# Experts' second product by channels over whole chunks, with a turn back to rows

**Profile.** One profiled execution on the slowest core, in us unless ns is written; L12 is line 12 of the kernel. 1 busy time (PEld: TensorE's weight loads), 2 busy tenths in 40 slices (PEclk: granted clock), 3 DMA queues, 4 the chain that ended last, 5 costly groups with the idle time before them and its releaser, 6 DMA issues.

```text
span 576.9 us, 9207 instructions
## 1 busy us (share of the span) xinstructions
PE 413.4 (72%) x2804; PEld 321.5 (56%) x2804; DVE 332.5 (58%) x1464; ACT 274.7 (48%) x610; POOL 278.5 (48%) x316
## 2 busy tenths in 40 slices
PE   3787768878878787885866040079999999997054
PEld 2553746766566584763736030038877888777043
DVE  2483888998898889989875521013332332242273
ACT  3445676777756778574644130033344334342033
POOL 6020212216757657676866776704446544565200
PEclk9956696795958769688555555579999999999565
DMA  4037790010131101011000000030333133210597
GB/s 134 3 129 285 276 382 2 36 40 9 53 125 38 39 11 48 20 40 39 28 22 7 8 10 5 0 138 27 121 116 108 54 115 114 79 38 32 208 397 291
DMA packets 23691, 52.32 MB, mean 91 GB/s; under 512 B 6585, under 2 KB 11787, under 8 KB 23648
## 3 DMA queue, kind: packets, MB, share of 16 engines
q1 hardware_dynamic: 15840, 36.92, 17.8%
q0 software_dynamic: 6656, 10.69, 5.7%
q10 hardware_dynamic: 1152, 4.19, 1.8%
HBM read 23.12 MB, written 31.88 MB: 95 GB/s over the span
## 4 chain that ended last, share of the span: by engine, by line
PE 37%; DVE 18%; POOL 13%; issue 11%; DMA 7%; ACT 6%; SPq 6%; POOLq 0%; ACTq 0%; DVEq 0%
POOL slots L517 10%; PE fb L945 6%; PE misc L956 6%; PE md L945 6%; PE gx L956 6%; SPq L441 5%; DMA out<-xfT 3%; PE md L868 2%; PE md L874 2%; PE fa L932 2%; DVE yn L1128 2%; PE fb L840 2%; DVE T L1113 1%; PE gx L902 1%; DMA slots<-xr,slot 1%
## 5 line engine op out<-in xcount | busy, mean ns | idle before, releaser
L517 POOL DMA_INDIRECT slots<-xr,slot x128 | 130.3, 1018 | 41.1 <-issue 41.1
L590 POOL DMA_INDIRECT pair<-yo,dest x80 | 78.7, 984 | 86.0 <-DVE yo L1318 65.1
L731 ACT ACTIVATE he<-fb,b1c 128x512 f32<-128x512 f32 (+1 forms) x48 | 29.2, 616 | 115.3 <-PE fb L945 115.3
L956 PEld LDWEIGHTS gx<-w,he 128*128 128x128 f32 x320 | 37.6, 192 | 4.0 <-issue 3.6
L956 PEld LDWEIGHTS misc<-w,he 128*128 128x128 f32 x320 | 37.5, 192 | 3.6 <-issue 3.1
L945 PE MATMUL fb<-gT,w 128*128 128x512 f32 (+1 forms) x96 | 39.4, 534 | 0.0
L945 PE MATMUL md<-gT,w 128*128 128x512 f32 (+1 forms) x96 | 38.3, 521 | 0.0
L956 PE MATMUL misc<-w,he 128*128 128x128 f32 x320 | 37.7, 275 | 0.0
L956 PE MATMUL gx<-w,he 128*128 128x128 f32 x320 | 37.7, 275 | 0.0
L508 POOL TENSOR_TENSOR rrs<-rvar,mhalf 128x8 f32<-128x8 f32 x8 | 13.2, 1644 | 49.7 <-DVE rvar L1068 49.7
L932 PE MATMUL fa<-ident,g 128*128 128x128 f32 x80 | 13.4, 288 | 33.0 <-DMA g<-slots 33.0
(11 more groups left out here) (223 smaller groups left out, 1003.4 us busy)
## 6 DMA issues: line engine op xcount, KB each, us to landing
pair<-zero SPq DMA_DIRECT2D x16, 512.0 KB, 6.8
slots<-empty SPq DMA_DIRECT2D x8, 660.0 KB, 7.8
g<-slots SPq DMA_DIRECT2D x8, 660.0 KB, 5.5
xin<-in_x SPq DMA_DIRECT2D x8, 512.0 KB, 3.8
w<-in_w SPq DMA_DIRECT2D x16, 256.0 KB, 3.5
slots<-xr,slot POOLq DMA_INDIRECT x128, 2.3
out<-xin ACTq DMA_DIRECT2D x4, 512.0 KB, 4.8
out<-xfT ACTq DMA_DIRECT2D x4, 512.0 KB, 4.9
```

Of the source, the lines that this page charges most:

```text
L517: pool.indirect_dma_start(out=slots_d.ap(), out_offset=bass.IndirectOffsetOnAxis(ap=slot[b % 2][:, k, j:j + 1], axis=0), in_=xr[b % 2][:, ...
L590: pool.indirect_dma_start(out=pair_d.ap(), out_offset=bass.IndirectOffsetOnAxis(ap=dest[par][:, t:t + 1], axis=0), in_=yo[par][:, t, :], i ...
L731: act.activation(he[q % 2][:, f, 0:n], first_ps[f][:, 0:n], ACT.Gelu, bias=b1c[:, bass.ds((2 * i + par) * FC + f, 1)]).then_inc(s["gelu_do ...
L956: last = pe.matmul(second_ps[q % 2][:, t * P:(t + 1) * P], he[q % 2][:, f, t * P:(t + 1) * P], w2[par][:, f, :], start=(f == 0), stop=(f = ...
```

**Old kernel.**

- time, median of 3 (range): 584.45 us (583.11 to 587.62)
- the profiled execution: 578.83 us, span 576.9 us
- busy: PE, PEld: 413.4 us (72%), 321.5 us (56%)
- busy: DVE, ACT, POOL: 332.5 us (58%), 274.7 us (48%), 278.5 us (48%)
- chain that ended last, by engine: PE 37%, DVE 18%, POOL 13%, issue 11%, DMA 7%
- mean granted TensorE clock: 0.773

**Task.**

```python
def _L1_ffn_ref(x, gate_w, w1, b1, w2, b2):
    B, T, D = (4, 2048, 128)
    E, K, F = (8, 2, 512)
    C = math.ceil(1.25 * N / E)
    ...
    buf = jnp.zeros((E, C + 1, Dx), x.dtype).at[flat_e, pos_safe].set(xf[token_ids])
    expert_in = buf[:, :C]
    h = jax.nn.gelu(jnp.einsum('ecd,edf->ecf', expert_in, w1) + b1[:, None, :], approximate=False)
    expert_out = jnp.einsum('ecf,efd->ecd', h, w2) + b2[:, None, :]
    gathered = expert_out[flat_e, jnp.minimum(pos_safe, C - 1)]
    w = (topk_vals.reshape(N * K) * keep).astype(x.dtype)
    out = (gathered * w[:, None]).reshape(N, K, Dx).sum(axis=1)
```

**Modification.** The second product takes w2 as weights and the hidden values of a whole chunk as the moving side, so it comes out by channels. ScalarE evicts it with the bias added, TensorE turns it back tile by tile, and DVE multiplies the turned rows by the slots' weights. Both PSUM buffers of the second product now serve one role each. The input rows of a chunk are turned two chunks ahead, after the second product, and stand between it and the turn back. The bias is loaded by channels (1024 single values) behind the image loads instead of broadcast at the start, and the slot weights are worked out in a place of their own.

```diff
-        second_ps = [gx, misc]
+        outT_ps, outrow_ps = gx, misc
...
-            (b2r[:].rearrange("p e c -> p (e c)"), A["b2"].partition_broadcast(P)),
...
+            sp.dma_start(b2c[:], A["b2"].rearrange("(e c) -> c e", e=E),
+                         allow_slow_non_contiguous=True).then_inc(s["b2_in"], 16)
...
+            def save_out(i, q):
+
+                par, c = q // len(CHUNKS), q % len(CHUNKS)
+                n = (CHUNKS[c][1] - CHUNKS[c][0]) * P
+                at = QS * i + q
+                wait_alone(act, "m2_done", at + 1)
+                used(act, "out_turned", at)
+                act.activation(outT[:, 0:n], outT_ps[:, 0:n], ACT.Identity,
+                               bias=b2c[:, bass.ds(2 * i + par, 1)]).then_inc(s["outT_saved"], 1)
+
+            def experts(i):
+                for q in range(QS):
+                    gelus(i, q)
+                    if q > 0:
+                        save_out(i, q - 1)
+                    elif not isinstance(i, int) or i > 0:
+                        save_out(i - 1, QS - 1)
...
             def second_product(i, q):
                 par, c = q // len(CHUNKS), q % len(CHUNKS)
+                n = (CHUNKS[c][1] - CHUNKS[c][0]) * P
                 at = QS * i + q
                 wait_alone(pe, "gelu_done", FC * (at + 1))
-                used(pe, "y_ready", at - 1)
-                t0, t1 = CHUNKS[c]
-                for t in range(t1 - t0):
-                    for f in range(FC):
-                        last = pe.matmul(second_ps[q % 2][:, t * P:(t + 1) * P], he[q % 2][:, f, t * P:(t + 1) * P],
-                                         w2[par][:, f, :], start=(f == 0), stop=(f == FC - 1))
+                used(pe, "outT_saved", at)
+                for f in range(FC):
+                    last = pe.matmul(outT_ps[:, 0:n], w2[par][:, f, :], he[q % 2][:, f, 0:n],
+                                     start=(f == 0), stop=(f == FC - 1))
                 last.then_inc(s["m2_done"], 1)
+
+            def turn_out(i, q):
+
+                c = q % len(CHUNKS)
+                at = QS * i + q
+                wait_alone(pe, "outT_saved", at + 1)
+                used(pe, "y_ready", at)
+                for t in range(CHUNKS[c][1] - CHUNKS[c][0]):
+                    last = pe.transpose(outrow_ps[:, t * P:(t + 1) * P], outT[:, t * P:(t + 1) * P], ident[:])
+                last.then_inc(s["out_turned"], 1)
 
             def experts(i):
                 for q in range(QS):
-                    if q + 1 < QS:
-                        turn_rows(i, q + 1)
-                    elif not isinstance(i, int) or i < E // 2 - 1:
-                        turn_rows(i + 1, 0)
                     first_product(i, q)
                     if q > 0:
                         second_product(i, q - 1)
                     elif not isinstance(i, int) or i > 0:
                         second_product(i - 1, QS - 1)
+                    if q + 2 < QS:
+                        turn_rows(i, q + 2)
+                    elif not isinstance(i, int) or i < E // 2 - 1:
+                        turn_rows(i + 1, q + 2 - QS)
+                    if q > 0:
+                        turn_out(i, q - 1)
+                    elif not isinstance(i, int) or i > 0:
+                        turn_out(i - 1, QS - 1)
...
             def weigh(i, q):
...
-                wait_alone(dve, "m2_done", QS * i + q + 1)
-                bias = b2r[:, bass.ds(2 * i + par, 1), :].to_broadcast([P, t1 - t0, P])
-                link(dve.tensor_tensor(rows, second_ps[q % 2][:, 0:(t1 - t0) * P].rearrange("p (t c) -> p t c", c=P),
-                                       bias, ALU.add))
-                dve.tensor_tensor(rows, rows, bc(wsl[par][:, t0:t1].unsqueeze(2), [P, t1 - t0, P]), ALU.mult
+                at = QS * i + q
+                wait_alone(dve, "out_turned", at + 1)
+                dve.tensor_tensor(yo[par][:, t0:t1, :], outrow_ps[:, 0:(t1 - t0) * P].rearrange("p (t c) -> p t c", c=P),
+                                  bc(wsl[par][:, t0:t1].unsqueeze(2), [P, t1 - t0, P]), ALU.mult
                                   ).then_inc(s["y_ready"], 1)
```

More of the change, by code:

```diff
@@ L135 @@
 }
-EXPERT_LINKS, SUM_LINKS = 5, 1
+EXPERT_LINKS, SUM_LINKS = 2, 1
 def image_order(engine):
@@ L233, in bass_metaformer @@
         b1c = sb("b1c", [P, E * FC])
-        b2r = sb("b2r", [P, E, P])
+        b2c = sb("b2c", [P, E])
+        outT = sb("outT", [P, 512])
         w1 = [sb(f"w1_{i}", [P, F]) for i in range(2)]
@@ L371, in bass_metaformer @@
               "gT_saved m1_done gelu_done m2_done y_ready dest_ready y_sent0 y_sent1 yl_loaded0 yl_loaded1 "
-              "yl_loaded2 yl_loaded3 o_ready o_turned oT_saved stored0 stored1 vec_chain stood")
+              "yl_loaded2 yl_loaded3 o_ready o_turned oT_saved stored0 stored1 vec_chain stood b2_in outT_saved out_turned")
         def used(eng, name, value):
@@ L722, in _, with gelus @@
                 STAGES[stage](step, b)
[L724 to L728, removed]
-                    for f in range(FC):
[L730 to L734, removed]
+            QS = 2 * len(CHUNKS)
+            def gelus(i, q):
+                par, c = q // len(CHUNKS), q % len(CHUNKS)
+                n = (CHUNKS[c][1] - CHUNKS[c][0]) * P
+                at = QS * i + q
+                for f in range(FC):
+                    wait_alone(act, "m1_done", FC * at + f + 1)
+                    act.activation(he[q % 2][:, f, 0:n], first_ps[f][:, 0:n], ACT.Gelu,
+                                   bias=b1c[:, bass.ds((2 * i + par) * FC + f, 1)]).then_inc(s["gelu_done"], 1)
+            def save_out(i, q):
+                par, c = q // len(CHUNKS), q % len(CHUNKS)
+                n = (CHUNKS[c][1] - CHUNKS[c][0]) * P
[11 more added lines that the diff above has]
+                        save_out(i - 1, QS - 1)
+            act.wait_ge(s["b2_in"], 16)
+            ends_apart(act, E // 2, experts)
+            save_out(E // 2 - 1, QS - 1)
             def save(i):
@@ L949, in second_product @@
                 par, c = q // len(CHUNKS), q % len(CHUNKS)
+                n = (CHUNKS[c][1] - CHUNKS[c][0]) * P
                 at = QS * i + q
                 wait_alone(pe, "gelu_done", FC * (at + 1))
-                used(pe, "y_ready", at - 1)
-                t0, t1 = CHUNKS[c]
-                for t in range(t1 - t0):
-                    for f in range(FC):
-                        last = pe.matmul(second_ps[q % 2][:, t * P:(t + 1) * P], he[q % 2][:, f, t * P:(t + 1) * P],
-                                         w2[par][:, f, :], start=(f == 0), stop=(f == FC - 1))
-                last.then_inc(s["m2_done"], 1)
+                used(pe, "outT_saved", at)
+                for f in range(FC):
+                    last = pe.matmul(outT_ps[:, 0:n], w2[par][:, f, :], he[q % 2][:, f, 0:n],
+                                     start=(f == 0), stop=(f == FC - 1))
+                last.then_inc(s["m2_done"], 1)
+            def turn_out(i, q):
[6 more added lines that the diff above has]
+                last.then_inc(s["out_turned"], 1)
             def experts(i):
                 for q in range(QS):
-                    if q + 1 < QS:
-                        turn_rows(i, q + 1)
-                    elif not isinstance(i, int) or i < E // 2 - 1:
-                        turn_rows(i + 1, 0)
                     first_product(i, q)
@@ L970, in experts @@
                         second_product(i - 1, QS - 1)
+                    if q + 2 < QS:
[6 more added lines that the diff above has]
+                        turn_out(i - 1, QS - 1)
             turn_rows(0, 0)
+            turn_rows(0, 1)
             ends_apart(pe, E // 2, experts)
             second_product(E // 2 - 1, QS - 1)
+            turn_out(E // 2 - 1, QS - 1)
             def turn_back(i):
@@ L1296, in save_rows, with slot_weights @@
                 dve.tensor_copy(gT[q % 2][:, 0:n], fa[q % 2][:, 0:n]).then_inc(s["gT_saved"], 1)
[L1297 to L1307, removed]
+            def slot_weights(i, par):
+                used(dve, f"y_sent{par}", 16 * ET * i)
+                mine = erank[:, bass.ds(2 * i + par, 1)]
+                col = lambda k: g[par][:, :, k]
+                dve.scalar_tensor_tensor(wa[:], col(I1C), mine, col(W1C), ALU.is_equal, ALU.mult)
+                dve.scalar_tensor_tensor(wb[:], col(I1C), mine, col(W2C), ALU.not_equal, ALU.mult)
+                link(dve.tensor_scalar(second[:], col(I1C), mine, float(N), ALU.not_equal, ALU.mult))
+                link(dve.tensor_tensor(wsl[par][:], wa[:], wb[:], ALU.add))
+                dve.tensor_tensor(dest[par][:], second[:], col(DESTC), ALU.add).then_inc(s["dest_ready"], 1)
+                wait_alone(dve, "dest_ready", 2 * i + par + 1)
             def weigh(i, q):
@@ L1312, in weigh @@
                 t0, t1 = CHUNKS[c]
-                rows = yo[par][:, t0:t1, :]
-                wait_alone(dve, "m2_done", QS * i + q + 1)
```

(22 more changed lines are left out.)

**Outcome.** Run time went up by 4.5%.

The kernel became slower: 610.15 us (median of 4, 609.90 to 613.28) against 584.50 us (median of 4, 583.11 to 587.62). The ratio is 1.0447, with a 95% interval of 1.0394 to 1.0500, so the loss is 25.7 us. The profiled execution after took 613.28 us; two further executions took 608.88 and 614.22 us.

A forecast was written before the change was run, and what follows sets the result against it. TensorE alone was taken to bound the kernel where the change acts. 584.45 - 2.6 (second products) + 8.8 (transposes) + 8.4 (gaps) + 0.5 (end) - 0.4 (start) = 599 us; predicted 598.5 us, range 592 to 606.

The forecast's parts named there:

- The direction and the mechanism: Whole kernel: slower by over 1%, chance 0.91, from added transposes and TensorE waiting in order for bias and eviction.
- a gap of 0.35 us for each of 24 chunks, 8.4 us: Between second product and turn back: TensorE waits for ScalarE's eviction, covered only by input turns; 8.4 us added.
- The 0.1 us of hand-over: Estimate added to ScalarE's eviction of 0.69 us (512 columns) or 0.47 (256) between second product and turn back.
- Work on TensorE: Experts' stage: 80 added transposes cost 8.8 us, second products in 512-column matmuls save 2.6 us.
- The end: GpSimd's last ten sends still follow the same chunk; their path gains eviction and turn, loses a DVE pass: +0.5 us.
- The start: Start of the kernel: one DMA issue of 0.43 us fewer, counted as -0.4 us.
- DVE's relief: Experts' stage: DVE's saved work was claimed to be worth nothing in time.
- The way to no loss: Experts' stage: eviction hides wholly behind input turns, matmuls and transposes run closer; 590 us without gap; within 1%, chance 0.07.
- transposes at half price: Turns back to rows on TensorE: with no gap and the added transposes costing half, the time is 586 us.
- A lower clock from the gaps: TensorE in the experts' stage: slow-side risk that gaps lower the clock, as in the image stages; no size given.

**Why the prediction was right and wrong.**

**The direction and the mechanism were right, the size of one term was not.** 598.5 us (592 to 606) was forecast and 610.15 measured, against 584.50 before. The main cause is the hand-over from TensorE to ScalarE and back in every chunk: TensorE makes the second product, stands still until ScalarE has evicted it, and only then turns it back to rows. With the turn back moved one chunk later, where the eviction hides behind the next first product, the kernel took 590.0 us. With the wait removed altogether, by turning a resident tile in its place (the output then holds other values), it took 586.9. Both stand against 582.4 us for the kernel before in the same job. The stage took 187.0 us after the change, 166.8 with the turn moved, 166.2 without the wait and 160.7 before: 20 to 21 of its 26.3 us are the hand-over.

**The step that failed: "a gap of 0.35 us for each of 24 chunks, 8.4 us".** This is TensorE's wait for the eviction, less the input turns that stand between the second product and the turn back. It measured about 20.8 us and was mis-sized in two ways.

- The gap as such, where the waits are on constants, was right: from the product's end to the turn back 0.76 us pass, less 0.43 of input turns is 0.33. What was missed is that four turns which start on an idle TensorE take 0.66 us where four in a stream take 0.44. So a chunk loses 0.33 + 0.22 = 0.55 us. The Trainium skill, "TensorE: Matmul & The Clock Gate", section "Step-by-step: what each phase is for", says that the drain of one matmul overlaps the fill of the next, and that an isolated one can't hide it. The trace agrees in kind, with 0.22 us once per gap. It doesn't tell this apart from the weight load of the first turn (0.14 us): that load starts together with the turn behind a gap and ahead of it in a stream.
- Twelve of the 24 chunks run in a loop of two passes. There the three chunks of an expert take 23.04 us in the mean of the first pass and 22.88 in that of the second, against 21.06 unrolled: 0.63 us more for each chunk. The 0.1 us of hand-over was a guess, and the looped passes show 0.20 to 0.35 us ahead of the eviction and 0.29 behind it in its place. The 512-column first products behind the turn are longer too (1.95 us against 1.72 for two; why isn't shown), and the first of a pass waits 0.43 us more in one case. With the loops unrolled the kernel took 599.2 us, and the stage took 180.0 instead of 187.0. The two looped passes take 91.84 us after the change and the same two unrolled 84.26, so 7.6 us went; 0.6 of it came back at the start of the stage, which took 7.43 us from the first turn to the second chunk's first product, against 6.80. There the granted clock rose from 0.50 to 1.00 about 5 us after the first turn, against about 4. (The kernel without the wait had the longer start too, 7.40 us.) With the turn moved one chunk later, waits on register values cost TensorE nothing, as before the change: it never ran dry. The Trainium skill, "Advanced Engine Details and Errata", section "Sequencer Loop", has the sequencer push engine instructions into a queue ahead of the engine. The trace agrees: with the turn moved, the loop's waits are all still there and TensorE shows no wait from 390 to 535 us. Unrolling takes away the waits on register values, the increments behind them and the loops' own steps together, so which of them costs the 0.63 us stays open.

Together 12 x 0.55 + 12 x (0.55 + 0.63) = 20.8 us, where 8.4 was forecast. The difference of 12.4 us takes the 599 forecast to 611.4.

**Work on TensorE: right.** 8.8 us of transposes less 2.6 us for wider second products made 6.2. With the turn moved later, three chunks take 19.39 us (500.68 to 520.07) against 18.62 before (404.69 to 423.31), 0.77 us for each expert and 6.2 us for eight.

**The end: small, and of the other sign.** +0.5 us was forecast, on the ground that GpSimd's last ten sends would still run without a stop behind the third last chunk. The stage's 26.3 us less 6.2 and 20.8 leave -0.7, a remainder that no run measured by itself. The ground didn't hold. The first of the ten sends came 25.3 us later than before, counted from the stage's first turn (146.5 us against 171.8). Then GpSimd caught up with TensorE and waited 1.79 us for the last chunk but one, where sends before stood 0.30 us apart, which adds 1.5 us; against this, one of the ten sends before took 0.5 us longer than any of the ten after. The sum also counts gaps and turns of the last two chunks that end behind the first of these sends and so delay the end only through that wait.

**The start: -0.4 us was forecast, for one transfer less to issue; the queue shows it, the time can't.** With one issue less, the block loads begin at 7.33 us instead of 7.82. But the experts' start scatters over 8 us between profiles of the same image stages.

**DVE's relief was worth nothing: right.** Its busy time in a stretch of 19 us fell from 6.0 us to between 3.3 and 4.3. From the second chunk on TensorE waited for DVE neither before nor after.

**The rivals.** The way to no loss (590 us, or 586 with transposes at half price) wanted the eviction to hide behind the input turns, and it can't: 0.70 us is longer than 0.43 us. The transposes cost their full price: four take 0.43 us even with nothing to wait for. A lower clock from the gaps didn't come: the granted clock stayed at 1.00, the 2.4 GHz level, with TensorE busy in 161.7 of the 177 us from 389 to 566.

**What to carry to other kernels.**

When an in-order engine is busy without a gap, a step that goes out to another engine and returns to it costs its whole latency, less the independent work that stands between. Count the work between the two in the program's order (0.43 us here against 0.76 to 1.24 for a large chunk), and put the return one step later if it is short: that alone gave back 20 of 26 us here. Size such a gap from a hand-over in the same kind of code: waits in a loop may be free as long as the engine always has work queued, and once it runs dry, the looped code lost 1.18 us a chunk here where the unrolled lost 0.55.

**What the runs showed that was not expected.**

- An exposed hand-over in the loop takes 0.20 to 0.35 us (TensorE to ScalarE) and 0.29 us (ScalarE to TensorE), against 0.02 and 0.04 us in unrolled code with waits on constants.
- Four transposes take 0.66 us behind a gap and 0.44 us in a stream; in the loop the two following 512-column products take 1.95 us instead of 1.72.
- The image stages ended between 379.1 and 386.8 us in five profiles, and between 379.1 and 386.8 too in the four that share their code. A difference of this size between two profiles says nothing of a change until the stage in question is measured by itself.
